# Down products of a mixture's last chunk in three split passes

**Profile.** How to read it: one execution, slowest core, us unless ns; L and a number is a source line. 1 busy time by engine, 2 the same in 40 slices (tenths; PEclk the granted TensorE clock), 3 DMA queues, 4 the chain that set the end, 5 groups by cost and what they waited for, 6 DMA issues and landing times.

```text
span 518.1 us, 7999 instructions
## 1 busy us (share of the span) xinstructions
PE 502.8 (97%) x1933; PEld 299.1 (58%) x1933; DVE 423.4 (82%) x1624; ACT 384.7 (74%) x570; POOL 247.1 (48%) x291
## 2 busy tenths in 40 slices
PE   8789999999999999999999999999989999999997
PEld 6345555555555556555555555555555566666664
DVE  5888888988898888888888888898887656876754
ACT  4768888888888888888888888888887753545332
POOL 3445555566556566655556655566655530201000
PEclk9999999999999999999999999999999999999999
DMA  8200010001000000100010001000000000707070
GB/s 246 95 16 1 7 41 15 0 5 41 15 5 20 20 15 5 40 16 0 5 41 15 5 0 41 15 5 20 20 1 1 2 0 13 171 0 184 1 184 20
DMA packets 19527, 17.51 MB, mean 34 GB/s; under 512 B 8605, under 2 KB 14237, under 8 KB 19509
## 3 DMA queue, kind: packets, MB, share of 16 engines
q1 hardware_dynamic: 18644, 16.58, 12.4%
q10 hardware_dynamic: 864, 0.73, 0.4%
HBM read 9.96 MB, written 1.05 MB: 21 GB/s over the span
## 4 chain that ended last, share of the span: by engine, by line
PE 87%; DVE 5%; POOL 3%; issue 2%; ACT 2%; DMA 1%; DVEq 0%; POOLq 0%
PE bank L442 19%; PE bank L433 15%; PE bank L308 12%; PE bank L598 7%; PE bank L455 6%; PE bank L430 5%; PE bank L350 4%; PE bank L355 4%; PE bank L351 4%; PE bank L558 3%; PE bank L557 3%; PE bank L556 3%; DVE hf L1042 1%; PE bank L554 1%; DVE stI L1006 1%
## 5 line engine op out<-in xcount | busy, mean ns | idle before, releaser
L442 PE MATMUL bank<-hid,wf 128*128 128x512 f32 x256 | 120.2, 592 | 0.0
L915 POOL TENSOR_TENSOR rsD<-veD,c_half 128x4 f32<-128x4 f32 x32 | 37.8, 1180 | 118.0 <-DVE veD L1023 118.0
L433 PE MATMUL bank<-x,wf 128*128 128x512 f32 x192 | 93.0, 593 | 0.0
L758 ACT ACTIVATE hid<-bank,vbf 128x512 f32<-128x512 f32 x128 | 77.6, 693 | 1.9 <-PE bank L433 1.9
L442 PEld LDWEIGHTS bank<-hid,wf 128*128 128x128 f32 x256 | 46.1, 190 | 46.6 <-issue 31.3
L433 PEld LDWEIGHTS bank<-x,wf 128*128 128x128 f32 x192 | 35.0, 189 | 33.3 <-issue 16.3
L1113 DVE TENSOR_SCALAR x<-bank,vln 128x256 f32<-128x256 f32 x64 | 31.9, 540 | 23.8 <-PE bank L308 23.8
L1042 DVE TENSOR_SCALAR xhB<-bank,meanB,rsB 128x128 f32<-128x128 f32 x128 | 43.7, 404 | 9.2 <-POOL rsB L915 9.2
L1042 DVE TENSOR_SCALAR xhD<-bank,meanD,rsD 128x128 f32<-128x128 f32 x128 | 43.7, 404 | 7.2 <-POOL rsD L915 2.9
L728 ACT ACTIVATE g<-bank,vbf 128x512 f32<-128x512 f32 x31 | 21.4, 690 | 35.8 <-PE bank L442 35.8
L308 PEld LDWEIGHTS bank<-ident,y 128*128 128x128 f32 x256 | 29.5, 140 | 26.3 <-POOL y L935 12.9
(11 more groups left out here) (175 smaller groups left out, 1087.9 us busy)
## 6 DMA issues: line engine op xcount, KB each, us to landing
wf<-in_w_f SPq DMA_DIRECT2D x16, 256.0 KB, 2.6
hid<-kv_full SPq DMA_DIRECT2D x12, 256.0 KB, 4.2
x<-kv_full SPq DMA_DIRECT2D x9, 256.0 KB, 5.0
wu<-in_w_unit SPq DMA_DIRECT2D x10, 192.0 KB
wqkv<-in_w_qkv SPq DMA_DIRECT2D x7, 192.0 KB, 2.3
x<-in_x SPq DMA_DIRECT2D x4, 256.0 KB, 5.5
qk<-kv_full SPq DMA_DIRECT2D x3, 256.0 KB, 4.9
out<-ot SPq DMA_DIRECT2D x3, 256.0 KB, 2.2
```

What stands on the lines that cost most here:

```text
L433: mm = nc.tensor.matmul(ps_ff[j][:], wf1[:, j * P:(j + 1) * P], x2[(c - 2) % CH][:], start=True, stop=True)
L442: mm = nc.tensor.matmul(ps_f0[:], wf2[:, j, :], hid[:, j, :], start=(j == 0), stop=(j == FJ - 1))
L758: nc.scalar.activation(hid[:, j, :], ps_ff[j][:], ACT.Gelu_apprx_tanh, bias=vbf1[:, j:j + 1]).then_inc(h_ready, 1)
L915: nc.gpsimd.tensor_tensor(rs[buf(k, n)][:], ve[buf(k, n)][:], c_half[:], ALU.pow).then_inc(rstd_ready[k], 1)
```

**Timings so far.**

| | us |
|---|---|
| median of 3 runs | 519.76 (519.69 to 519.83) |
| the profiled execution's own time | 519.92 |
| its span in the profile | 518.1 |
| TensorE busy | 502.8 (97% of the span) |
| VectorE busy | 423.4 (82%) |
| ScalarE busy | 384.7 (74%) |
| GpSimd busy | 247.1 (48%) |

**Computes.**

```python
g = jnp.einsum('nh,ehf->enf', xf, gate_w)
u = jnp.einsum('nh,ehf->enf', xf, up_w)
y = jnp.einsum('enf,efh->enh', jax.nn.silu(g) * u, down_w)
routed = jnp.einsum('enh,ne->nh', y, combine)
shared = jax.nn.silu(xf @ shared_gate_w) * (xf @ shared_up_w) @ shared_down_w
return (shared + routed).reshape(B, S, H)
```

**Modification.** For the first eight of the last chunk's ten units (indices 30 to 37), the down product becomes three passes with `fp32r` operands. ScalarE copies `sc` into its rounded high part, GpSimd subtracts that from `sc` to get the low part; both go into buffers of the layers that are no longer in use, two of each in turn. The down weights of these units are split in the same way, one unit at a time, by ScalarE and GpSimd during the third chunk. The last two units keep plain float32 products. VectorE, which writes `sc` again three units later, now waits for the low part too.

```diff
--- before.py
+++ after.py
@@ -105,6 +105,7 @@
         spread = [hid[:, j, :] for j in range(FJ)] + [x2[0][:], x2[1][:], x2[2][:], qk[:]]
         sg, su = [ek, eq], [mk, mq]
         sc = [sb(f"sc{i}", [P, G]) for i in range(3)]
+        sc_hi, sc_lo = xs_hi[2:], xs_lo[2:]
         yf = sb("yf", [P, G])
         ot = [sb(f"ot{i}", [P, T, D]) for i in range(2)]
 
@@ -158,6 +159,8 @@
         wu_hi_ready, wu_lo_ready = sem("wu_hi_ready"), sem("wu_lo_ready")
         h_hi_ready, h_lo_ready = sem("h_hi_ready"), sem("h_lo_ready")
         sg_ready, su_ready, sc_ready = sem("sg_ready"), sem("su_ready"), sem("sc_ready")
+        sc_hi_ready, sc_lo_ready = sem("sc_hi_ready"), sem("sc_lo_ready")
+        wd_hi_ready, wd_lo_ready = sem("wd_hi_ready"), sem("wd_lo_ready")
         ld_spread = [sem(f"ld_spread{e}") for e in range(E)]
         yf_ready, out_tm, ot_ready = sem("yf_ready"), sem("out_tm"), sem("ot_ready")
         stored = [sem(f"stored{i}") for i in range(2)]
@@ -201,6 +204,10 @@
 
             if extra and place in extra:
                 extra[place]()
+
+        def split(i):
+
+            return i - (CH - 1) * U if (CH - 1) * U <= i < CH * U - 2 else -1
 
         def unit_done(eng, i):
 
@@ -594,8 +601,18 @@
                     pe.wait_ge(yf_ready, HB * c)
                 if i == 0:
                     pe.wait_ge(h_ready, FJ * NI)
-                unit_done(pe, i)
-                mm = nc.tensor.matmul(ps_y[:], wu[:, u, 2, :], sc[i % 3][:], start=(u == 0), stop=(u == U - 1))
+                k = split(i)
+                if k < 0:
+                    unit_done(pe, i)
+                    mm = nc.tensor.matmul(ps_y[:], wu[:, u, 2, :], sc[i % 3][:], start=(u == 0), stop=(u == U - 1))
+                else:
+                    pe.wait_ge(wd_hi_ready, u + 1)
+                    pe.wait_ge(wd_lo_ready, u + 1)
+                    pe.wait_ge(sc_hi_ready, k + 1)
+                    nc.tensor.matmul(ps_y[:], wu_hi[:, u, 2, :], sc_hi[k % 2][:], start=(u == 0), stop=False)
+                    nc.tensor.matmul(ps_y[:], wu_lo[:, u, 2, :], sc_hi[k % 2][:], start=False, stop=False)
+                    pe.wait_ge(sc_lo_ready, k + 1)
+                    mm = nc.tensor.matmul(ps_y[:], wu_hi[:, u, 2, :], sc_lo[k % 2][:], start=False, stop=False)
                 mm.then_inc(down_mm, 1)
 
             def broadcast(i):
@@ -870,6 +887,15 @@
                 if i >= 2:
                     act.wait_ge(su_ready, i - 1)
                 nc.scalar.activation(sg[i % 2][:], gates(i)[:], ACT.Silu).then_inc(sg_ready, 1)
+                k = split(i - 1)
+                if k >= 0:
+                    unit_done(act, i - 1)
+                    if k >= 2:
+                        act.wait_ge(down_mm, i - 2)
+                        act.wait_ge(sc_lo_ready, k - 1)
+                    nc.scalar.activation(sc_hi[k % 2][:], sc[(i - 1) % 3][:], ACT.Copy).then_inc(sc_hi_ready, 1)
+                if c == 2 and u < U - 2:
+                    nc.scalar.activation(wu_hi[:, u, 2, :], wu[:, u, 2, :], ACT.Copy).then_inc(wd_hi_ready, 1)
                 if i == 0:
                     last_norm(1, NI - 2)
                 if i == U + 5:
@@ -985,6 +1011,13 @@
             for i in range(FIRST, CH * U - 2):
                 c, u = divmod(i, U)
                 n = c + 1
+                k = split(i)
+                if k >= 0:
+                    pool.wait_ge(sc_hi_ready, k + 1)
+                    if k >= 2:
+                        pool.wait_ge(down_mm, i - 1)
+                    nc.gpsimd.tensor_tensor(sc_lo[k % 2][:], sc[i % 3][:], sc_hi[k % 2][:].bitcast(F32),
+                                            ALU.subtract).then_inc(sc_lo_ready, 1)
                 if i == U + 2:
                     rstd("D", NI - 1)
                 if n < CH:
@@ -993,6 +1026,10 @@
                         norm_bias(n)
                     if u == 6:
                         split_h(n)
+                if c == 2 and u < U - 2:
+                    pool.wait_ge(wd_hi_ready, u + 1)
+                    nc.gpsimd.tensor_tensor(wu_lo[:, u, 2, :], wu[:, u, 2, :], wu_hi[:, u, 2, :].bitcast(F32),
+                                            ALU.subtract).then_inc(wd_lo_ready, 1)
                 if i - FIRST in LATE_LOW:
                     split_weights_lo(ORDER[LATE_LOW[i - FIRST]:LATE_LOW[i - FIRST] + 1])
 
@@ -1316,6 +1353,8 @@
                     dve.wait_ge(up_mm, i + 1)
                 if i >= 3:
                     dve.wait_ge(down_mm, i - 2)
+                    if split(i - 3) >= 0:
+                        dve.wait_ge(sc_lo_ready, split(i - 3) + 1)
                 if u < SHARED:
                     nc.vector.tensor_tensor(sc[i % 3][:], up_bank[i % 2][:], sg[i % 2][:], ALU.mult).then_inc(su_ready, 1)
                 elif c == 0:
```

**Predicted.** TensorE alone was taken to bound the last chunk, at 2.26 us a unit; eight down products save 8 x (0.86 - 0.70) = 1.28 us, so 519.76 - 1.28 = 518.5 us, range 518.0 to 519.2.

**Effect.** About level: a run takes 0.21% less time than it did.

| | before | after |
|---|---|---|
| median of 22 runs each, us | 519.84 | 518.67 |
| the profiled execution's own time, us | 519.92 | 518.72 |
| its span, us | 518.1 | 516.9 |
| TensorE busy, us | 502.8 | 501.3 |
| ScalarE busy, us | 384.7 | 390.3 |

The ratio is 0.9979 with a 95% interval of 0.9972 to 0.9986: faster by 0.21%, or 1.17 us.

The account below looks back on a forecast made before the run.

Parts of the forecast that it names:

- The down product costs TensorE 0.16 us less, and operand shapes equal to the gate product's give it the gate product's price: Last chunk, eight down products: three passes at 0.70 us replace plain float32 at 0.86 us, removing 1.28 us.
- The side work in the last chunk stays hidden: Per split unit, ScalarE's 0.63 us copy and GpSimd's 1.28 us subtraction finish 0.4 to 0.5 us before the third pass.
- The weight splits of the third chunk add nothing to TensorE: Third chunk: splits cost ScalarE and GpSimd well under a microsecond a unit, where both have room; nothing added to TensorE.
- A small loss at the chunk's start, behind the previous chunk's scaled sum: Last chunk's start: the previous chunk's scaled sum delays one activation; a small loss called possible, with no size given.
- The other side: the low part late by 0.2 to 0.3 us in each unit, with a late routing step in the third chunk, 520.9 us: Last chunk: subtraction slowed by VectorE's traffic or copy held in ScalarE's queue, third passes wait; about 520.9 us; slower 0.04.

**Why the prediction was right, and which steps of it were off.**

The main cause. A down product in three split passes costs TensorE 0.23 + 0.23 + 0.24 = 0.70 us, in plain float32 0.86 us, and in the last chunk TensorE was all that the end waited for. Eight products give 8 x 0.16 = 1.28 us; the stretch that holds them, from the transposes of the routing weights to the eighth down product, went from 22.27 to 20.98 us, 1.29 us less. A kernel with the three passes but none of the splitting work had the same 20.98 us and took 518.50 us, and one with a fourth pass was 1.87 us longer in that stretch and took 520.4 us in the faster half of its runs, more than the 519.8 of before. Both say that the number of passes sets the price, and that the margin is three of 0.233 us against two float32 instructions of 0.43 us.

The Trainium skill, "FP8 and Floating Point Precision", section "TensorE Precision Notes", says that true FP32 takes four passes through the array. The trace shows two instructions a product, 0.86 us in sum, which fits four passes of 0.215 us; a split pass, with a weight load of its own, took 0.233 us, so three for four save 0.16 of 0.86 us, somewhat under a fifth and not a quarter.

Point by point:

- "The down product costs TensorE 0.16 us less, and operand shapes equal to the gate product's give it the gate product's price": right, to the hundredth.
- "The side work in the last chunk stays hidden": right, and shown, since leaving it all out changed nothing in the last chunk. The spare time was met by luck. The prediction said 0.4 to 0.5 us between the end of the subtraction and the third pass, but its own figures (1.3 and 1.87 us behind a gate product) give 0.57, and the trace has 0.73 (499.15 to 499.88 us in the chain), since the low part was ready at 3.23 us behind the gate product's start and not at 3.4. What it left out works the other way: the pass's weight load is issued ahead of the pass's turn in the chain, at 499.49 us, and stands behind the same wait. That leaves 0.34 us to the load. With an added half subtraction on GpSimd the held passes ended 0.55 us after their low part, where the pass in the changed kernel ended 0.96 us after it (499.15 to 500.11), so about 0.41 us were spare before TensorE would lose anything: an estimate, inside the 0.4 to 0.5.
- "The weight splits of the third chunk add nothing to TensorE": wrong, by 0.09 us. They fitted in both engines' idle time, but GpSimd's subtraction for the eighth unit (0.46 us) ran while VectorE multiplied two SBUF tiles, and that multiplication took 0.95 us instead of 0.68. Routing weights came later, and TensorE waited 0.31 us instead of 0.24 before transposing them. Only part of the 0.27 us came through, as VectorE's idle time before a later multiplication took up the rest (0.46 us before, 0.28 after). With the subtraction started 1.6 us later the 0.68 and the 0.24 us were back. The Trainium skill, "SBUF — State Buffer", section "Who interferes with whom", says that a VectorE instruction with two SBUF inputs contends with a GpSimd instruction that reads SBUF, since they share a read interface, and that one with at most one SBUF input, outside the two-port modes, does not. The trace agrees: the multiplications that take one input from PSUM took 0.69 us beside GpSimd too.
- "A small loss at the chunk's start, behind the previous chunk's scaled sum": did not come. Units take 2.10 us from the first.
- "The other side: the low part late by 0.2 to 0.3 us in each unit, with a late routing step in the third chunk, 520.9 us": of the two the late routing step did act, with the 0.09 us above. The late low part is a real mechanism that did not act here. With an added half subtraction on GpSimd, seven of the eight third passes waited, a held unit took 2.42 us, and the kernel took 520.56 us, 0.8 us more than before. The stretch was 1.98 us longer than in the changed kernel, with 0.28 to 0.33 us lost in each of six units.

So the sum is -1.28 + 0.09 = -1.19 us, measured as -1.20 in the spans and -1.17 in the medians. The measured 518.67 us lies 0.17 above the forecast of 518.5 and inside its range; 0.09 of that is the delay by the weight split, and 0.08 that the kernel before measured 519.84 us here and not 519.76.

**What to carry to other kernels.**

Where TensorE alone sets the end, price each product by what the chain of waits gives its instructions, not by their own durations, and take the new price from a product of the same shape and type in the same trace. Then follow each helper's result to the first instruction that stands behind its wait, the weight load included, even where the weights are long ready, and compare the two times; idle share doesn't answer this. Last, look for GpSimd work that would land on a VectorE instruction with two SBUF inputs, even in a stretch where both have room: here it cost 0.27 us on VectorE and 0.09 us at the end, and moving it by less than one unit of work took both away.

**What the runs showed of the hardware.**

VectorE and GpSimd held each other up where VectorE read two SBUF tiles. Beside GpSimd's subtraction VectorE's two-SBUF-input multiplication went from 0.68 to 0.95 us, beside a longer subtraction of 1.27 us (in the third chunk of the kernel before) even to 1.44 us, and in the run with the added half subtraction both were stretched in turn (VectorE 0.69 to 1.03, GpSimd 0.73 to 1.07 us). In these three cases VectorE's multiplication started 0.06, 0.37 and 0.82 us behind GpSimd's subtraction and ended 0.54 to 0.55 us behind its end, less than the 0.68 us of a whole multiplication.

The two groups of times, some 1.1 us apart in every kernel with more than seven runs (all seven of the kernel without splitting work lie in the lower one), have a trace of each side. One profiled execution fell in the upper group, that of the moved weight split, and it parts from the others in the first 40 us. Its TensorE windows (stretch; length, busy and instructions; granted clock; DMA share; GB/s), and then those of the changed kernel:

```profile
28.00:29.00 1.00, 0.27 (x3) 0.88 0.00 0
29.00:30.00 1.00, 1.00 (x3) 0.50 0.00 0
...
31.00:32.00 1.00, 1.00 (x2) 0.50 0.00 0
32.00:33.00 1.00, 1.00 (x3) 0.91 0.00 0
```

```profile
28.00:29.00 1.00, 0.31 (x3) 1.00 0.00 0
29.00:30.00 1.00, 0.96 (x5) 1.00 0.00 0
```

For some 3 us TensorE ran at 0.50, the lower of its two levels (1.2 instead of 2.4 GHz), and a float32 product (two instructions) that began there took 1.75 us where the other execution shows 1.02. Before it fell the engine had been busy for 1.08 of 2 us (26 to 28 us) and 0.27 of the next one. That does not tell the executions apart: in the changed kernel, with 1.00 and 0.31 and the same work, the clock stayed up, and so it did with 1.08 and 0.27 in the execution with the added half subtraction. Up to there the slower execution had been 0.16 us ahead of the changed kernel's (transposes at 27.49 against 27.65 us); by 38 us it was 0.90 us behind (the chain's reciprocal root on GpSimd at 38.02 against 37.12). So the fall cost 1.06 us, and some 0.08 of it was won back on the way to the last chunk (transposes at 490.89 against 490.07). That every run of the upper group has this cause is likely and not shown: the distance is the same, and the mean granted clock of all upper runs is 0.992 to 0.997, but it is 0.995 to 0.998 in many runs of the lower group too, and only this one was profiled.
